# The first pair's scores and exponentials in the last query round, with three rewritten stages and a new order at row changes

## What was changed

The first pair's keys, scores and exponentials are made inside the last query round, between that round's own products. In the query stage the two small products are turned round: the 64 columns of a head are now the weights and the long side streams, the two heads of a pair go to output partitions 0 to 63 and 64 to 127, and the results are transposed back; mixes run two rounds ahead, folds too, with two sets of folded maps. At row changes VectorE stages the next pair's key weights earlier, and looks through fewer weight tiles ahead of it. In self-attention the column sums are two rounded-float passes over a high and a low half of the probabilities, in place of one float32 pass, and v has two banks. The third layer norm, its transposes and the first eight weight loads of the feed-forward stage are put into the last output projection (`hidden_front`); the feed-forward stage holds 16 weight tiles and 4 pairs of rounded hidden tiles where it held 8 and 2, and keeps the masked copy as 16-bit numbers.

```diff
# query stage, TensorE
-                    for i in range(2):
-                        for c in range(CQ):
-                            mm = pe.matmul(mix_bank[:, i * R:(i + 1) * R], wlat[u][:, i, c, 0:K],
-                                           wlat[u][:, i, c, K:K + R], start=(c == 0), stop=(c == CQ - 1))
+                    for c in range(CQ):
+                        for i in range(2):
+                            mm = pe.matmul(mix_bank[i * R:(i + 1) * R, 0:K], wlat[u][:, i, c, K:K + R],
+                                           wlat[u][:, i, c, 0:K], start=(c == 0), stop=(c == CQ - 1))
                     mm.then_inc(mix_summed, 1)
+                def turn_mix(p):
+                    pe.wait_ge(mix_out, p + 1)
+                    pe.transpose(mix_bank[:, K:K + 2 * R], mix_t[:, :], mem.ident[:, :]).then_inc(mix_turned, 1)
...
-                    for c in range(DT):
+                    for f in range(FB):
                         for i in range(2):
-                            col = (c % 4) * 2 * R + i * R
-                            mm = pe.matmul(fold_bank[c // 4][:, col:col + R], wq[u][:, i, c * P:(c + 1) * P],
-                                           mix[:, i * R:(i + 1) * R], start=True, stop=True)
+                            mm = pe.matmul(fold_bank[f][i * R:(i + 1) * R, :], mix[:, i * R:(i + 1) * R],
+                                           wq[u][:, i, f * W:(f + 1) * W], start=True, stop=True)
+                        mm.then_inc(fold_summed, 1)
...
+                for p in range(NP - 1):
+                    if p + 2 < NP:
+                        mixes(p + 2)
+                    queries(p, range(DT // 2))
+                    if p + 2 < NP:
+                        turn_mix(p + 2)
                     if p + 1 < NP:
+                        turn_folds(p + 1)
                     if p == context_from:
                         pe.wait_ge(rope.ready, LQ)
                     if 0 <= p - context_from < LQ:
                         for c in range(2):
                             context.tensor(pe, 0, 2 * (p - context_from) + c, context_banks)
+                    queries(p, range(DT // 2, DT))
+                    if p + 2 < NP:
+                        folds(p + 2)
+                p = NP - 1
+                first.keys(pe, 0)
+                queries(p, (0,))
+                first.keys(pe, 1)
+                pe.wait_ge(fold_lo_ready, FB * NP)
+                pe.wait_ge(q_ready, p)
+                first.scores(pe, 0)
+                queries(p, (1,))
+                first.scores(pe, 1)
+                first.keys(pe, 2)
+                queries(p, (2,))
+                first.keys(pe, 3)
+                first.scores(pe, 2)
+                queries(p, (3,))
+                first.scores(pe, 3)
+                queries(p, range(4, DT))
# cross-attention: the start of its own is gone (TensorE; ScalarE and VectorE alike)
-                keys(0, 0, 0, 0)
-                for c in range(LQ):
-                    if c < LQ - 1:
-                        keys(0, 0, c + 1, 0)
-                    scores(0, 0, c)
                 steps(pe, step)
# cross-attention, VectorE, end of a step
+                    if row_end and b < 2:
+                        largest(g, 0)
+                    elif ahead_exists(g, 2):
+                        stage(g + 2, *pair_ahead(b, p, 2), u)
                     if b >= 2:
                         rounding(g, 0, 1)
...
-                    if b < 2:
-                        if row_end:
-                            largest(g, 0)
-                            largest(g, 1)
+                    if row_end and b < 2:
+                        stage(g + 2, *pair_ahead(b, p, 2), u)
+                        largest(g, 1)
+                        largest(g, 2)
+                    elif b < 2:
                         largest(g, 2)
                         largest(g, 3)
...
-                    if ahead_exists(g, 2):
-                        stage(g + 2, *pair_ahead(b, p, 2), u)
# self-attention, TensorE
         def column_sums(h):
-            pe.wait_ge(normed, B * h + B)
-            pe.matmul(c_bank[:, :], ones[:, :], probs[:, :], start=True, stop=True).then_inc(col_summed, 1)
+            pe.wait_ge(normed, 2 * B * h + 2 * B)
+            pe.matmul(c_bank[:, :], ones[:, :], probs_hi[:, :], start=True, stop=False)
+            pe.matmul(c_bank[:, :], ones[:, :], probs_lo[:, :], start=False, stop=True).then_inc(col_summed, 1)
# output projection, TensorE
-        last_tiles(pe, 3, (2, 3))
+        turns[1](pe)
+        last_halves(pe, 3, (2, 3))
# feed-forward
-        scaled, lift = several(2, "scaled", [P, 2, T]), several(2, "lift", [P, 2, T])
-        w8 = several(NS, "w8", [P, D], BF16)
-        h8 = several(2, "h8", [P, 2, T], BF16)
+        scaled, lift = several(2, "scaled", [P, 2, T]), several(2, "lift", [P, 2, T], BF16)
+        h8 = several(NH, "h8", [P, 2, T], BF16)
+        w8 = front.w8 + several(NW8 - 8, "w8_", [P, D], BF16)
```

More of the change, by code:

```diff
@@ L352, in _ @@
                     query_map(p)
+                for p in range(2):
+                    first.load(sp, p)
             @block.gpsimd
@@ L437, in _ @@
                 turn.scalar(act, 0)
[L438 to L443, removed]
+                fold_copied(0)
+                turn.scalar(act, 1, range(DT // 2))
+                folds_hi(0)
+                turn.scalar(act, 1, range(DT // 2, DT))
+                for p in range(NP):
+                    if p + 1 < NP:
+                        fold_copied(p + 1)
+                        folds_hi(p + 1)
                     if 0 <= p - context_from < LQ:
@@ L467, in _ @@
                 norm.vector(dve, 1, lambda b: dve.wait_ge(x_in[b], 16))
[L468 to L475, removed]
+                mix_copied(0)
+                turn.vector(dve, 0, range(DT // 2))
+                mix_done(0)
+                turn.vector(dve, 0, range(DT // 2, DT))
+                mix_copied(1)
+                turn.vector(dve, 1, range(DT // 2))
+                folds_lo(0)
+                mix_done(1)
+                turn.vector(dve, 1, range(DT // 2, DT))
+                for p in range(NP):
+                    if p + 2 < NP:
+                        mix_copied(p + 2)
+                        mix_done(p + 2)
+                    if p + 1 < NP:
+                        folds_lo(p + 1)
                     if 0 <= p - context_from < LQ:
@@ L739, in step @@
                         mix(g, 0, 0, row)
+                        if kind == "row_start" and b == 2:
+                            spread_maxima(g)
                         mix(g, 0, 1, row)
@@ L1057, in step @@
                     lo_chunk(g, 0, 1)
+                    if kind == "start":
+                        for i in range(2):
+                            inverse(0, i, 0)
                     if row_end:
@@ L1261, in vector, with half_added, half_ready @@
                 source_lo(dve, NS * j + u, u)
+    def half_added(dve, t, n):
+        dve.wait_ge(rows_summed, t + 1 + (n if t == B - 1 else 0))
+        rows = x[:, t, n * W:(n + 1) * W]
+        dve.tensor_tensor(rows, mem.bank[2 * t + n][:, :], rows, ALU.add).then_inc(added, 1)
+    def half_ready(dve, t, n):
+        dve.wait_ge(added, 2 * t + n + 1)
     def row_added(dve, t):
-        dve.wait_ge(rows_summed, t + 1)
         for n in range(2):
-            rows = x[:, t, n * W:(n + 1) * W]
-            dve.tensor_tensor(rows, mem.bank[2 * t + n][:, :], rows, ALU.add).then_inc(added, 1)
-        dve.wait_ge(added, 2 * t + 2)
+            half_added(dve, t, n)
+        half_ready(dve, t, 1)
     def tile(pe, t, u, start, stop):
@@ L1294, in head_tiles, with last_halves @@
         mm.then_inc(summed, 1)
+    def last_halves(pe, t, heads):
+        tok = slice(t * S, (t + 1) * S)
+        for u in heads:
+            pe.wait_ge(w_lo_ready, H - NS + u + 1)
+            pe.wait_ge(s_lo_ready, H - NS + u + 1)
+        for n in range(2):
+            cols = slice(n * W, (n + 1) * W)
+            for u in heads:
+                mm = product(pe, mem.bank[2 * t + n][:, :], s[u][:, 0, tok], s[u][:, 1, tok],
+                             w_hi[u][:, cols], w_lo[u][:, cols], False, u == NS - 1)
+            mm.then_inc(rows_summed, 1)
     def last_tiles(pe, t, heads):
@@ L1428, in sync @@
         following.sync_first(sp)
-        sp.wait_ge(earlier.rows_summed, B)
+        sp.wait_ge(earlier.rows_summed, B + 1)
         for u in range(2):
@@ L1554, in exponentials @@
             act.wait_ge(max_ready, h + 1)
+            if type(h) is not int:
+                act.wait_ge(normed, 2 * B * h)
+            elif h > 0:
+                act.wait_ge(normed, 2 * B * h)
             for b in range(B):
@@ L1664, in self_attention @@
     stage.tiles_rounded = tiles_rounded
+    stage.summed = summed
     stage.sync, stage.sync_last, stage.gpsimd = sync, sync_last, gpsimd
@@ L1669, in self_attention, with hidden_front, sb, sync @@
     return stage
```

(172 more changed lines are left out.)

513 lines of the change are left out of this document (319 added, 194 removed).

## What the kernel has to compute

```
x = x + cross_attention(layernorm(x), ctx)     # x: 4 x 128 x 1024, ctx: 4 x 2048 x 256, 16 heads
#   q_r = ((xn @ Wq.T) per head @ w_kc_q) @ W_qr          -> 64 numbers a head and token
#   k_r = rope(ctx) @ W_kr                                -> 64 numbers a head and context row
#   softmax(q_r k_r.T) @ rope(ctx) @ w_kc_kv, then @ Wo.T
x = x + self_attention(layernorm(x))           # 16 heads of 128
#   values = einsum('bhqk,bhkd->bhkd', probs, v): v[k] times the sum of probs[q, k] over the queries q
x = x + ffn(layernorm(x))                      # 1024 -> 4096 -> 1024, relu squared
#   each product: operands divided by (largest magnitude / 448), rounded to fp8 e4m3, multiplied
```

## The kernel as it stood

| what | before |
|---|---|
| time, median of three | 1659.42 us |
| the profiled execution's own time | 1658.38 us |
| its span | 1656.6 us |
| TensorE busy, share of the span | 1566.7 us, 95% |
| VectorE busy | 1104.4 us, 67% |
| ScalarE busy | 813.2 us, 49% |
| GpSimd busy | 370.4 us, 22% |
| granted TensorE clock, mean | 0.979 |

### Its profile

One profiled execution on the slowest core, in us unless ns is written; L12 is line 12 of the kernel. 1 busy time (PEld: TensorE's weight loads), 2 busy tenths in 40 slices (PEclk: granted clock), 3 DMA queues, 4 the chain that ended last, 5 costly groups with the idle time before them and its releaser, 6 DMA issues. The chain is left out here.

```text
span 1656.6 us, 26898 instructions
## 1 busy us (share of the span) xinstructions
PE 1566.7 (95%) x9548; PEld 1300.5 (79%) x9548; DVE 1104.4 (67%) x1864; ACT 813.2 (49%) x1378; POOL 370.4 (22%) x196
## 2 busy tenths in 40 slices
PE   7988999989999989999899998998999999997988
PEld 6976888878888877989798887887878887785433
DVE  4126777767777678787878775557656565548887
ACT  2123544544544555766576664326555555323453
POOL 0602600032300117000300003524334333440000
PEclk9998999999999999999999999999999999998999
DMA  8611423223323142222122223334445543321543
GB/s 349 211 43 56 148 87 118 90 67 137 108 87 108 52 143 65 80 80 64 61 83 80 77 87 124 114 140 153 152 152 181 191 160 120 110 74 52 170 116 120
DMA packets 65555, 191.01 MB, mean 115 GB/s; under 512 B 7232, under 2 KB 11456, under 8 KB 64704
## 3 DMA queue, kind: packets, MB, share of 16 engines
q1 hardware_dynamic: 65472, 189.89, 34.5%
HBM read 170.98 MB, written 18.87 MB: 115 GB/s over the span
## 5 line engine op out<-in xcount | busy, mean ns | idle before, releaser
L66 PE MATMUL bank<-xa_kn,xa_pt_hi 128*128 128x256 f32 x1024 | 299.5, 292 | 0.2 <-ACT xa_mixed L864 0.2
L68 PE MATMUL bank<-xa_kn,xa_pt_lo 128*128 128x256 f32 x1024 | 289.7, 283 | 0.0
L67 PE MATMUL bank<-xa_kn,xa_pt_hi 128*128 128x256 f32 x1024 | 289.5, 283 | 0.0
L66 PEld LDWEIGHTS bank<-xa_kn,xa_pt_hi 128*128 128x128 f32 x1024 | 194.7, 190 | 15.1 <-DVE xa_pt_lo L1002 10.1
L1002 DVE TENSOR_TENSOR xa_pt_lo<-bank,xa_pt_hi 128x512 fp32r<-128x512 f32 x256 | 165.1, 685 | 53.3 <-ACT xa_pt_hi L853 51.0
L67 PEld LDWEIGHTS bank<-xa_kn,xa_pt_hi 128*128 128x128 f32 x1024 | 195.2, 191 | 3.6
L68 PEld LDWEIGHTS bank<-xa_kn,xa_pt_lo 128*128 128x128 f32 x1024 | 194.9, 190 | 0.0
L849 ACT CAST xa_kr_hi<-bank 128x512 fp32r<-128x512 f32 x128 | 75.1, 587 | 231.6 <-PE bank L68 231.6
L987 DVE TENSOR_SCALAR_CACHE_REDUCE xa_probs<-bank 128x512 f32<-128x512 f32 x256 | 165.7, 684 | 3.2 <-PE bank L672 3.2
L66 PE MATMUL bank<-xt_hi,sa_w_hi 128*128 128x512 f32 (+1 forms) x408 | 164.6, 403 | 0.9 <-DVE xt_lo L199 0.6
L853 ACT CAST xa_pt_hi<-bank 128x512 fp32r<-128x512 f32 x256 | 139.0, 594 | 53.5 <-PE bank L640 53.4
(11 more groups left out here) (158 smaller groups left out, 3271.3 us busy)
## 6 DMA issues: line engine op xcount, KB each, us to landing
xa_w_tile<-in_ffn SPq DMA_DIRECT2D x96, 512.0 KB, 3.7
sa_w<-in_wqkv SPq DMA_DIRECT2D x48, 512.0 KB, 5.3
sa_f_raw<-in_ffn SPq DMA_DIRECT2D x32, 512.0 KB, 4.3
ml_w<-ffn SPq DMA_DIRECT2D x64, 256.0 KB, 2.7
qp_wlat<-in_wlat SPq DMA_DIRECT2D x16, 576.0 KB, 6.1
qp_wq<-in_wq SPq DMA_DIRECT2D x16, 512.0 KB, 4.6
rope_kv<-in_ctx SPq DMA_DIRECT2D x4, 2048.0 KB, 10.9
xa_wkv<-in_wkv SPq DMA_DIRECT2D x32, 256.0 KB, 2.6
```

The costliest lines, as they stand in the source:

```text
L66: pe.matmul(out, w_hi, m_hi, start=first, stop=False)
L67: pe.matmul(out, w_hi, m_lo, start=False, stop=False)
L68: return pe.matmul(out, w_lo, m_hi, start=False, stop=last)
```

## Timing with the edit

Faster: a run takes 3.7% less time than it did.

The changed kernel takes 1599.97 us (median of four, 1598.31 to 1601.28) against 1661.45 us of the kernel before in the same comparison; the ratio is 0.963, with a 95% interval of 0.9606 to 0.9654. 61.5 us are gone.

A forecast was written before the change was run, and what follows sets the result against it. The prediction took TensorE to bound the kernel nearly everywhere. Its terms, 12 + 9 + 15 + 6 + 9 + 10, summed to 61 us gained, giving 1598 us, between 1576 and 1622.

The forecast's parts named there:

- Row changes: Cross-attention's row changes: nearly all 26.2 us of waits behind key weights lie there; staging earlier by several looks gains 15 us.
- Query stage: Mixes and folds: paired heads side by side halve 55.6 us to 28, transposes cost about 8; 12 us counted.
- The wait for the rotation: Query stage: the context's rotation on GpSimd makes the faster rounds wait once, so 12 of 20 us are counted.
- Start of the cross-attention: Cross-attention start: with pair 0 ready, TensorE's idle 5.3 and 3.6 us and low clock go; 9 us.
- Self-attention: Self-attention: sixteen float32 column sums become two short passes each; no row prices them; 6 us put.
- The way to slower that was feared: Column sums wait 5 us in each of 16 heads, 80 us with 8 of transposes: 1704 us; slower 0.03.
- Third norm: Third norm, ahead of feed-forward: TensorE idle 6.4 and 4.0 us, reduced clock in the second; 9 us gained.
- Feed-forward: Feed-forward: four hidden buffers and 16-bit masks end most of 8.7 us of waits, shorten the change between matrices; 10 us.

## Review

### Why the sum was right and several of its terms were not

**The main cause.** The gain has four main parts, and the largest is the new order of VectorE at row changes, where the cross-attention's steps pass from one batch row to the next. In the kernel before, TensorE waited 26.2 us in all for the low halves of the next pair's key weights: 18.9 us at the three row changes (6.7, 6.7 and 5.5), 4.1 at the first pair's start and 3.4 at other steps. In the changed kernel that wait is absent and the 32 steps take 835.9 us in place of 858.4. With the old order put back alone the kernel took 1619.27 us against 1599.97, and the wait was back with 19.4 us. With only the staging (the subtraction that makes these halves) back at the end of the step it took 1609.68 us with 11.4 us of wait. At the third row change, where VectorE looks at no weight tiles, the wait was 5.5 us in both of these runs, so there the place of the staging decides. At the first two it was 6.7 and 4.2 us with the whole old order, 2.1 us and none with the staging alone put back; there it is mostly the looks (the place of the weights' maxima changed with them and was not isolated). The new order has a small price: TensorE waits 5.8 us for the low halves of the turned probabilities, 3.2 before and 3.1 with the old order put back.

The other parts are the start up to the first turn of probabilities, TensorE's first transposition of the cross-attention's steps (19.8 us), the feed-forward stage (10.9 us), and self-attention with the third norm (6.5 us).

**The time.** 1598 us was forecast, between 1576 and 1622, and 1599.97 measured. That the sum came so close is in part luck: its terms missed in both directions and cancelled.

- *Row changes, 15 us forecast, because staging comes earlier by several looks at weight tiles.* Right in the mechanism, too small: the steps became 22.5 us shorter. The forecast took the 26.2 us of waits to lie nearly all at the row changes, where 18.9 did, and let 11 of them remain without a reason; none remained.
- *Query stage, 12 us forecast, because two heads run side by side in different columns and because GpSimd's rotation makes TensorE wait once.* The size was right: with the first pair moved back to the cross-attention the last query product starts at 107.08 us, before the change at 119.40, so 12.3 us. The two reasons were right only in part. With the old operands in the new order of rounds the first turn came 9.1 us later, so that is what the turned operands gain there. The two small products did fall to about half, from 55.6 us busy to 30.4. But with the heads of a pair one after the other the folds still took 1.94 us a round and the kernel 1603.27 us; only the mixes grew, from 1.48 to 2.40 us. It is the shape of the product, 64 weight columns and a long streamed side, that makes a fold short: 3.68 us a round before, 1.94 after, in either order. By the Trainium skill, page "TensorEngine Tiling (Array Packing)", section "Key Properties", different tiles of the array can load weights and multiply in parallel. The mixes agree with it, 1.48 us alternating against 2.40 apart; the folds show no such difference, 1.94 us in both. The wait for the rotation is not in the changed kernel's list; in three of the six other runs it came once, with 0.7 us. What was lost lies elsewhere: TensorE waited 11.6 us for the latent maps in place of 9.0 (9.5 at the start, and 2.1 at the fourth pair's mixes, which the shorter rounds now reach before the transfer has landed) and 2.6 for the first turned mix, and the transposes took 10.7 us (8.3 and 2.4) in place of the 8 that were estimated.
- *Start of the cross-attention, 9 us forecast for the first pair's move.* This step failed. The gaps and the low clock did go: from 120 to 130 us the clock is 1.00 where it was 0.64. But with the pair's keys, scores and exponentials back at the start the kernel took 1601.21 us, 1.2 us more, and the ranges of the two overlap. At the first turn the move gains 3.4 us; then TensorE waits 1.9 us for GpSimd, which rounds the context for the values only after the change of program block and before the change did so while the first pair's start ran. Most of the idle time that was counted as the move's own was not: of the 19.8 us at the first turn 12.3 are the query stage's, 3.4 the move's, and 4.1 come from a shorter start, which the run with the pair moved back has too (19.6 us from the last query product to the first turn, 23.7 before). In that run TensorE waits 0.5 us for the low halves of the keys between its products, 2.6 before, and its products run at the lower clock for 2.7 us (111.81 to 114.54), 8.8 before (123.84 to 132.67). A candidate is the second bank for the first pair's keys, which stays in that run; it was not isolated.
- *Self-attention, 6 us forecast without a row to price it.* The price of the column sums came out as guessed. Between the same neighbours TensorE took 1.32 us with the float32 product (start to start, 1163.91 to 1165.23 us before) and 0.93 us with two rounded passes (1123.99 to 1124.92 after), so 0.39 us a head, and 5.9 us over the fifteen heads of this stretch. Part of it was given back at the first head, where the column sums now wait 6.0 us for the low halves of the probabilities and waited 2.7 before. The stretch gained 2.9 us. The way to slower that was feared, such a wait of 5 us in each of the 16 heads, came at one head only.
- *Third norm, 9 us forecast for 10.4 us of idle time.* This step failed too. The stretch up to the first product of the first matrix gained 3.6 us. From the last product of the output projection to that first product it is 12.3 us (1459.46 to 1471.80) in place of 17.1 (1503.53 to 1520.59), but most of that is transposes that now run earlier: TensorE is idle for 8.7 us between 1459 and 1472 us, only 1.7 less than the idle time counted. What sets the time is the chain of the last row, and that stayed. TensorE still waits 2.9 us for its normalised halves, 1.4 for the largest value and 4.3 for the first rounded slice, and from 1459 to 1472 us the mean clock is 0.64, between the levels of 1.2 and 2.4 GHz; before, it was 0.67 in the last 10 us ahead of the first matrix.
- *Feed-forward, 10 us forecast, from shorter waits for the rounded hidden tiles and a shorter change between the matrices.* The size was right: 10.9 us. The second matrix gave 6.8 of them (65.6 to 58.8 us from first to last start), and with two buffers in place of four it took 62.7, so the buffers are worth 3.9 us of it. The waits for the tiles fell from 8.7 to 3.9 us. The change between the matrices gave 1.9 us (from 6.9 to 5.0, last start to first start), and 1.9 more came from the first matrix, where a wait of 1.5 us for a weight transfer is gone that the forecast did not count.

**What stays open.** The run with the old operands took 1605.94 us where it was profiled and 1612.85 to 1621.58 in its other executions; no trace shows that difference, and its median is not used for what the operands gain. The rewritten self-attention, the third norm inside the projection, the 16 weight tiles and the 16-bit mask were not put back one by one; what is said of them is read from the two traces.

### What to carry to other kernels

Look for the work that stands in front of a small hand-over on an engine that is not the bottleneck: a 0.4 us subtraction of VectorE, put behind reciprocals and, at two of the three row changes, looks at weight tiles, cost the bottleneck 5.5 to 6.7 us at each. Before an idle stretch at a stage's start is counted as the gain of moving one piece, ask what else used that stretch; here GpSimd's rounding did, and took half of the 3.4 us back. When a stage ends in the chain of its last row, taking the other rows out of the way gains little: here 3.6 us, with 8.7 of 10.4 us of TensorE's idle time left.

### What the hardware showed that was not expected

In two places of this kernel a float32 product of 512 columns cost half with 64 weight columns of what it cost with 128. Four folds of 128x64 weights took 1.77 us (61.10 us to the next start at 62.87), 0.44 us each, the same with their heads apart (70.93 to 72.69); the column sum, with 128x128 weights and as many columns, cost about 0.86 us (1.32 us between its neighbours less two starts of 0.23). Neighbours in different columns did not matter for it, but they did where only 128 columns stream: 1.48 us against 2.40 for the same twelve products.

The 16-bit mask shortened VectorE's masking of 128x1024 numbers from 0.69 to 0.42 us, while the two operations that read the masked copy behind it, now with 16-bit numbers, kept their 1.23 us each.
